# Three PSUM banks for the maximum strips, one for the PV sums, in an eight-core state-space, attention and expert kernel

## The chip, the cores and the metric

The kernel runs on one Trainium2 chip (trn2) as one program on 8 cores. A batch entry takes two cores, each with half of every tile's tokens. The metric is the device time in microseconds (us) of the slowest core. Engines are named as in the profile: PE is TensorE (PEld its weight loads), DVE is VectorE, ACT is ScalarE, POOL is GpSimd, SP is SyncE, which issues the transfers.

## The reference, cut to what matters

```python
h = _layernorm(x) * (1 + ca) + sa
x = x + ga * _L0_attn_ref(h, ...)            # state-space layer (SSM), chunked
h = _layernorm(x) * (1 + cb) + sb
x = x + gb * _L0_ffn_ref(h, ...)

def _L0_ffn_ref(x, ...):
    h = x + _attention(_rmsnorm(x, ln1_w), wq, wk, wv, wo)   # 16 heads of 8, 1024 keys
    return h + _moe(_rmsnorm(h, ln2_w), gate_w, w1, w2, w3)  # 8 experts, top 2

scores = jnp.einsum('bqhd,bkhd->bhqk', q, k) * scale
probs = jax.nn.softmax(scores, axis=-1)
out = jnp.einsum('bhqk,bkhd->bqhd', probs, v)
```

## The kernel before, in words

**PSUM.** One tensor `bank` of 8 banks of 128x512 fp32. In the attention stage banks 0 to 3 hold scores (two steps of two banks), banks 4 and 5 hold strips and all other small products in turn, banks 6 and 7 hold PV sums (`with_v`) of even and odd units. The experts (`up`, `down`) use 0 to 3, and 6 and 7.

**Softmax with a true row maximum.** Attention runs in 8 units: two halves of a core's tokens (256 queries each), four quads of 4 heads. Before a unit's scores can be made, the row maxima of all its scores have to be known. PE makes them in *strips*: a product of queries and keys, 512 columns wide, into a bank (`fill`, kind "s", L1330), and DVE reduces a strip to its row maxima (`read`, L1536). Units have 16 strips each, 128 in all. After a unit's last strip DVE splits the maxima into bf16 parts in a chain of five or six small operations (L1554 to L1566, semaphore `max_split`); PE adds them to the queries (kind "m", L1338 and L1340), DVE copies the result into `q` (L1570), and the unit's scores may start. Every product of this kind is an *entry* with a number in one order, `stream`; entry n goes to bank 4 + n % 2, and PE fills it once DVE has read entry n - 2. Other kinds are "o" (a unit's sums turned, L1345), "a" and "p" (the attention output and its projection, L1349 and L1354), "n" and "r" (norm and router, L1358 and L1362).

**Where the entries stand.** 48 strips (those of the first half's keys 0 to 767) are *early*: PE and DVE do them between steps of the last SSM tiles. Their places are written out by hand in `EARLY_RUNS`, in the same time scale as the SSM's steps; an engine runs whatever has the lower place first, in order. A first group after them (`first`: four strips of unit 0, two of unit 1, "m" 0, two more strips) waits for the last quarter of q and k, which goes through HBM: DVE L895 makes the last part, SP stores it (L397, L399) and loads it (L408, L409). The other entries are spread over the 64 steps of the attention loop.

**The attention loop.** Step n is a unit u = n // 8 and a block of 128 keys. PE: `scores(n)` (L1377), half the step's entries, `with_v(n - 2)` (L1392), the other half. ACT: the exponential of step n (L1488), and at n % 8 == 2 the copy of the sums of the unit before (`copy_o`, L1453). `with_v` needs `probs_ready` of its step and, where it opens a unit, its bank free. `scores(n)` needs the exponential of step n - 2. Then 16 expert steps (`up` L1405, `silus` L1473, `hide` L1615, `down` L1420, `add` L1627).

Each engine works through its own instructions in order; semaphores tie them together. The unit switch of the sums, before:

```python
if kt == 0:
    if u >= 2:
        pe.wait_ge(o_copied, u - 1)
```

Of the kernel before, what the change touches and what calls it, by code (L numbers as in the profile page):

```python
# [32 lines left out]
HEADS = 4  # L33
HALVES = 2
QUADS = AH // HEADS
UNITS = HALVES * QUADS
# [1091 lines left out]
def attention_and_experts(nc, ctx, bank, w, keep, ssm, out):  # L1128
# [12 lines left out]
    KT = NT  # L1141

    QT = OWN // P // HALVES
    COLS = QT * P
# [11 lines left out]
    LAG = 2  # L1156
    N = UNITS * KT
# [5 lines left out]
    q, k, v_pad = keep["q"], keep["k"], keep["v"]  # L1163
# [23 lines left out]
    o_sb = sb("o_sb", [P, 2, COLS])  # L1187
# [23 lines left out]
    strip_read = sem("strip_read")  # L1211
# [6 lines left out]
    o_copied = sem("o_copied")  # L1218
# [34 lines left out]
    placed = [(SPAN * i / len(later), entry) for i, entry in enumerate(later)]  # L1253
# [9 lines left out]
    number = {}  # L1263
    for entry in stream:
        if entry[0] not in ("norm", "share"):
            number[entry] = len(number)

    def at(place):

        return [entry for where, entry in placed if int(where) == place]  # L1270
# [36 lines left out]
    def fill(pe, entry):  # L1307

        MM, TR = nc.tensor.matmul, nc.tensor.transpose
        if entry not in number:  # L1310
            return
        kind, of = entry[0:2]
        n = number[entry]
        if n == 0:
            ssm["banks_read"](pe, (4, 5))
            pe.wait_ge(ssm["qk_loaded"][0], QK_LOADED)
            pe.wait_ge(ssm["qk_loaded"][1], QK_LOADED)
        if n == len(early):
            pe.wait_ge(ssm["qk_loaded"][3], QK_LOADED)
        if n >= 2:  # L1320
            pe.wait_ge(strip_read, n - 1)
        to = bank[:, 4 + n % 2, :]
        if kind == "s":
            r, t, heads = STRIPS[half_of(of)][entry[2]]
            begin, end = KEY_RANGES[half_of(of)][r]
            if n < len(early) and r == 1:
                pe.wait_ge(ssm["qk_loaded"][2], QK_LOADED)
            for i, h in enumerate(heads):
                _, pair, odd = heads_of(of)[h]
                last = MM(to[:, i * (end - begin):(i + 1) * (end - begin)],  # L1330
                          q[half_rows(odd), pair, queries(of, slice(t * P, (t + 1) * P))],
                          k[half_rows(odd), pair, begin:end], start=True, stop=True)
        elif kind == "m":

            pe.wait_ge(max_split, of + 1)
            for i in range(HEADS // 2):
                pair = of % QUADS * HEADS // 2 + i
                MM(to[:, i * COLS:(i + 1) * COLS], ident_h[:], q[:, pair, queries(of)], start=True, stop=False)  # L1338
                for t in range(QT):
                    last = MM(to[:, i * COLS + t * P:i * COLS + (t + 1) * P], max_rows[:, of % 2, t, i, :], ident_h[:],  # L1340
                              start=False, stop=(t == QT - 1))
        elif kind == "o":
            pe.wait_ge(o_copied, of + 1)
            for t in range(QT):
                last = TR(to[:, t * P:(t + 1) * P], o_sb[:, of % 2, t * P:(t + 1) * P], ident[:])  # L1345
        elif kind == "a":
            pe.wait_ge(strip_read, number["o", (of + 1) * QUADS - 1] + 1)
            for b in range(BOTH):
                last = TR(to[:, b * P:(b + 1) * P], attn[:, of * BOTH + b, :], ident[:])  # L1349
        elif kind == "p":  # L1350
            pe.wait_ge(experts_loaded, EXPERTS_LOADED)
            pe.wait_ge(strip_read, number["a", of] + 1)
            for b in range(BOTH):
                last = MM(to[:, b * D:(b + 1) * D], aT[:, b, :], wo[:], start=True, stop=True)  # L1354
        elif kind == "n":
            pe.wait_ge(n3_ready, of + 1)
            for b in range(BOTH):
                last = TR(to[:, b * P:(b + 1) * P], n3[:, b, :], ident[:])  # L1358
        elif kind == "r":
            pe.wait_ge(strip_read, number["n", of] + 1)  # L1360
            for b in range(BOTH):
                last = MM(to[:, b * NE:(b + 1) * NE], n3T[:, of, b, :], router[:], start=True, stop=True)  # L1362
        last.then_inc(strip_filled, 1)

    def tensor(pe):
        MM = nc.tensor.matmul

        def scores(n):
            u, kt = n // KT, n % KT
            if kt == 0:  # L1370
                pe.wait_ge(strip_read, number["m", u] + 1)
            if n >= 2:
                pe.wait_ge(probs_ready, n - 1)
            else:
                ssm["banks_read"](pe, (2 * n, 2 * n + 1))
            for h, pair, odd in heads_of(u):
                last = MM(bank[:, 2 * (n % 2) + odd, h // 2 * COLS:(h // 2 + 1) * COLS],  # L1377
                          k[half_rows(odd), pair, kt * P:(kt + 1) * P], q[half_rows(odd), pair, queries(u)],
                          start=True, stop=True)
            last.then_inc(scores_ready, 1)  # L1380

        def with_v(n):

            u, kt = n // KT, n % KT
            pe.wait_ge(probs_ready, n + 1)
            if kt == 0:
                if u >= 2:
                    pe.wait_ge(o_copied, u - 1)
                else:
                    ssm["banks_read"](pe, (6 + u,))  # L1390
            for h in range(HEADS):
                last = MM(bank[32 * h:32 * h + 32, 6 + u % 2, 0:COLS], v_pad[:, kt, u % QUADS * HEADS + h, :],  # L1392
                          probs[:, n % RING, slot_of(h), :], start=(kt == 0), stop=(kt == KT - 1))
            last.then_inc(pv_done, 1)

        def up(t, e):
            n = t * NE + e
            if n == 0:

                pe.wait_ge(probs_ready, N)  # L1400
            if n >= 2:
                pe.wait_ge(hidden_ready, n - 1)
            for m, ws in enumerate((w1, w3)):
                for i in range(KB):
                    last = MM(bank[:, 2 * m + n % 2, i * BOTH * P:(i + 1) * BOTH * P],  # L1405
                              ws[:, e, i * P:(i + 1) * P], n3T[:, t, :, :].rearrange("p b s -> p (b s)"),
                              start=True, stop=True)
                last.then_inc(up_ready, 1)

        def down(t, e):  # L1410
            n = t * NE + e
            pe.wait_ge(hidden_ready, n + 1)
            if n < 2:

                pe.wait_ge(o_copied, UNITS - 1 + n)
            else:
                pe.wait_ge(added, n - 1)
            for b in range(BOTH):
                for i in range(KB):
                    last = MM(bank[:, 6 + n % 2, b * D:(b + 1) * D], hidden[:, n % 2, i, b * P:(b + 1) * P],  # L1420
                              w2[:, e, i, :], start=(i == 0), stop=(i == KB - 1))
            last.then_inc(down_ready, 1)

        for entry in first:
            fill(pe, entry)
        for n in range(N):
            scores(n)
            todo = at(n)
            for entry in todo[:len(todo) // 2]:
                fill(pe, entry)  # L1430
            if n >= LAG:
                with_v(n - LAG)
            for entry in todo[len(todo) // 2:]:
                fill(pe, entry)
        for n in range(N - LAG, N):
            with_v(n)
        for n in range(STEPS * NE):
            up(*divmod(n, NE))
            if n:
                down(*divmod(n - 1, NE))  # L1440
            for entry in at(N + n):
                fill(pe, entry)
        down(STEPS - 1, NE - 1)

    def scalar(act):
        A = nc.scalar.activation

        def copy_o(u):
            act.wait_ge(pv_done, KT * (u + 1))
            if u >= 2:  # L1450

                act.wait_ge(strip_read, number["o", u - 2] + 1)
            nc.scalar.copy(o_sb[:, u % 2, :], bank[:, 6 + u % 2, 0:COLS]).then_inc(o_copied, 1)  # L1453

        def root(t):
            act.wait_ge(strip_read, number["p", t] + 1)
# [27 lines left out]
        for n in range(N):  # L1484
            act.wait_ge(scores_ready, n + 1)
            if n >= RING:
                act.wait_ge(pv_done, n - RING + 1)
            A(probs[:, n % RING, :, :].rearrange("p h s -> p (h s)"),  # L1488
              bank[:, 2 * (n % 2):2 * (n % 2) + 2, :].rearrange("p k s -> p (k s)"), ACT.Exp).then_inc(probs_ready, 1)
            if n % KT == LAG and n > KT:  # L1490
                copy_o(n // KT - 1)
            beside(n)
        copy_o(UNITS - 1)
# [10 lines left out]
    def read(dve, entry):  # L1504
# [24 lines left out]
            return  # L1529
        n = number[entry]  # L1530
        dve.wait_ge(strip_filled, n + 1)
        frm = bank[:, 4 + n % 2, :]
        if kind == "s":
            r, t, heads = STRIPS[half_of(of)][entry[2]]
            ranges = KEY_RANGES[half_of(of)]
# [265 lines left out]
```

## Time and profile before

| what | value |
|---|---|
| device time, median of 3 runs | 316.06 us (315.88 to 316.33) |
| the profiled execution, its own time | 316.94 us |
| its span on the slowest core, core 1 | 315.1 us |
| spans of the 8 cores | 308.5 to 315.1 us |
| granted TensorE clock, mean of core 1 | 0.831 |
| PE busy / DVE busy / ACT busy | 260.3 (83%) / 234.6 (74%) / 164.0 (52%) us |

The profiled execution took 0.88 us longer than the median run, and 1.8 us of its time lie outside the span. The page has a strip of 40 slices (7.88 us each) for every engine; the timeline gives single instructions; the chain follows what released what back from the last instruction. Times below are us from the start of core 1's span.

### The profile page before, as it was taken

The numbers are of one execution on the slowest core, as the hardware profiler recorded it, in microseconds if no ns is written. First come the engines' busy times: TensorE is split into PE (matmuls) and PEld (weight loads), VectorE is DVE, ScalarE is ACT, GpSimd is POOL, SyncE is SP. The second block draws the span as 40 slices with busy tenths as digits, with TensorE's granted clock in tenths as the row PEclk, the third lists the DMA queues.
The fourth block names the chain that finished last, engine by engine and source line by source line (L and its number), as shares of the span: only waits on it lengthen the run. The fifth ranks groups of instructions, "written<-read, shape, count | busy, mean of one in ns | idle before, by whom it ended". The sixth has DMA issues, their size and how long they took to land.

```text
span 315.1 us, 6563 instructions; the slowest of 8 cores (308.5 to 315.1 us)
## 1 busy us (share of the span) xinstructions
PE 260.3 (83%) x2512; PEld 149.6 (47%) x2512; DVE 234.6 (74%) x573; ACT 164.0 (52%) x293; POOL 60.3 (19%) x88
## 2 busy tenths in 40 slices
PE   1878695889777886868676799999999989999994
PEld 1646553757455443313221233333333334989993
DVE  3596979988698686697887868887888743557644
ACT  4555465286457553120310148878877878375220
POOL 9005168154607864000000000000000000000000
PEclk9965989587797995555555559999999999999999
DMA  5938010010015250104026700000000000000000
GB/s 121 234 81 147 1 16 2 0 15 2 2 14 141 68 142 7 31 25 112 10 75 184 327 0 3 2 0 3 2 0 2 2 0 2 1 2 0 20 0 17
DMA packets 26611, 14.28 MB, mean 45 GB/s; under 512 B 13300, under 2 KB 25204, under 8 KB 26196
## 3 DMA queue, kind: packets, MB, share of 16 engines
q1 hardware_dynamic: 26580, 13.86, 17.1%
q8 instruction: 20, 0.33, 0.4%
q14 instruction: 11, 0.09, 0.1%
HBM read 11.04 MB, written 3.60 MB: 46 GB/s over the span
## 4 chain that ended last, share of the span: by engine, by line
PE 42%; issue 16%; POOL 15%; DVE 15%; DMA 4%; ACT 3%; SPq 2%; DVEq 0%; POOLq 0%; ACTq 0%
PE bank L1392 9%; PE bank L1330 8%; PE bank L1405 8%; DVE row_max L1536 8%; POOL x_pad L620 7%; POOL x_to L630 5%; PE bank L1377 4%; PE bank L1420 4%; DMA k<-k_stack 2%; DMA x_all<-in_u 2%; POOL x_ds L625 2%; POOL x_dt L613 2%; DVE conv L763 2%; PE bank L1338 1%; PE bank L1345 1%
## 5 line engine op out<-in xcount | busy, mean ns | idle before, releaser
L1536 DVE TENSOR_REDUCE row_max<-bank 128x1 f32<-128x512 f32 (+1 forms) x128 | 82.9, 686 | 21.1 <-PE bank L1330 18.9
L1488 ACT ACTIVATE seg_mix<-bank 128x1024 f32<-128x1024 f32 x64 | 65.1, 1026 | 37.1 <-PE bank L1377 34.4
L1330 PE MATMUL bank<-k,q 64*128 64x512 bf16 (+1 forms) x160 | 55.2, 433 | 14.8 <-DVE row_max L1536 10.5
L1392 PE MATMUL bank<-seg_mix,v 128*32 128x256 f32 x512 | 41.8, 400 | 0.2 <-ACT seg_mix L1488 0.2
L1330 PEld LDWEIGHTS bank<-k,q 64*128 64x128 bf16 x160 | 12.9, 101 | 59.5 <-DVE row_max L1536 42.1
L1377 PE MATMUL bank<-q,k 64*128 64x256 bf16 x256 | 36.8, 283 | 0.0
L763 DVE SCALAR_TENSOR_TENSOR conv<-pre,conv_w,conv 128x256 f32<-128x256 f32 x48 | 24.2, 565 | 0.5 <-ACT conv L469 0.5
L1615 DVE TENSOR_TENSOR seg_rhs<-seg_rhs,bank 128x512 f32<-128x512 f32 x16 | 11.0, 687 | 17.3 <-ACT seg_rhs L1473 16.0
L1473 ACT ACTIVATE seg_rhs<-bank 128x512 f32<-128x512 f32 x16 | 9.6, 597 | 23.5 <-PE bank L1405 23.4
L620 POOL TENSOR_TENSOR x_pad<-rows,dt 32x256 f32<-32x256 f32 x32 | 21.0, 656 | 2.0
L1420 PEld LDWEIGHTS bank<-x_to,seg_rhs 128*128 128x128 f32 x128 | 16.6, 191 | 1.2 <-DVE seg_rhs L1615 0.3
L1392 PEld LDWEIGHTS bank<-seg_mix,v 128*32 128x32 f32 x512 | 10.3, 109 | 14.3 <-issue 10.4
L1420 PE MATMUL bank<-x_to,seg_rhs 128*128 128x128 f32 x128 | 17.0, 276 | 0.0
L1405 PE MATMUL bank<-n3T,x_pad 128*128 128x256 f32 x64 | 16.6, 383 | 0.0
L1377 PEld LDWEIGHTS bank<-q,k 64*128 64x128 bf16 x256 | 12.8, 96 | 7.7 <-ACT seg_mix L1488 1.2
L1405 PE MATMUL bank<-n3T,xc 128*128 128x256 f32 x64 | 16.4, 379 | 0.0
L630 POOL TENSOR_TENSOR x_to<-x_dt,decays 32x256 f32<-32x256 f32 (+2 forms) x24 | 16.1, 690 | 0.0
L636 POOL TENSOR_TENSOR state<-state,decays 128x256 f32<-128x256 f32 x8 | 5.6, 698 | 40.4 <-PE bank L1016 40.4
L809 DVE TENSOR_TENSOR seg_mix<-seg_mix,cb_block 128x512 f32<-128x512 f32 x16 | 11.7, 731 | 2.0 <-issue 1.2
L1405 PEld LDWEIGHTS bank<-n3T,xc 128*128 128x128 f32 x64 | 12.2, 190 | 1.6
L946 PE MATMUL bank<-hT,w_in 128*128 128x256 f32 x32 | 12.0, 528 | 0.0
L1405 PEld LDWEIGHTS bank<-n3T,x_pad 128*128 128x128 f32 x64 | 10.9, 191 | 1.2 <-issue 0.4
(204 smaller groups left out, 447.5 us busy)
## 6 DMA issues: line engine op xcount, KB each, us to landing
k<-k_stack SPq DMA_DIRECT2D x4, 512.0 KB, 6.0
q<-q_stack SPq DMA_DIRECT2D x4, 256.0 KB, 3.7
x_pad<-in_w_T SPq DMA_DIRECT2D x1, 1024.0 KB, 7.3
xc<-in_w_T SPq DMA_DIRECT2D x1, 1024.0 KB, 9.3
x_to<-in_w_T SPq DMA_DIRECT2D x1, 1024.0 KB, 11.8
seg_rhs<-in_neg_delta SPq DMA_DIRECT2D x4, 192.0 KB
k_stack<-qk_part SPq DMA_DIRECT2D x4, 192.0 KB, 2.7
x_all<-in_u_own SPq DMA_DIRECT2D x1, 512.0 KB, 5.9
```

Source lines behind the costliest of these rows:

```text
L620: last = POOL.tensor_tensor(x_pad[own, s, :, k * HP:(k + 1) * HP], x_rows[own], spread(dt[own, of, heads], HP), ALU.mult)
L630: last = POOL.tensor_tensor(as_heads(x_to[before, s, k, :]), as_heads(x_dt[before, s, :]), spread(decays[before, of, TO_BLOCK + k, heads], ...
L763: V.scalar_tensor_tensor(out=conv[:, n, :], in0=taps, scalar=conv_w[:, n, k:k + 1], in1=conv[:, n, :], op0=ALU.mult, op1=ALU.add).then_inc ...
L809: V.tensor_tensor(mix[:, n % RING, :].rearrange("p (h l) -> p h l", h=HALF), seg[:, n % RING, :].rearrange("p (h l) -> p h l", h=HALF), re ...
L946: last = MM(bank[:, at, j * G * P:(j + 1) * G * P], w_in[:, XBC0 + n * P:XBC0 + (n + 1) * P], hT[:], start=True, stop=True)
L1330: last = MM(to[:, i * (end - begin):(i + 1) * (end - begin)], q[half_rows(odd), pair, queries(of, slice(t * P, (t + 1) * P))], k[half_rows ...
L1377: last = MM(bank[:, 2 * (n % 2) + odd, h // 2 * COLS:(h // 2 + 1) * COLS], k[half_rows(odd), pair, kt * P:(kt + 1) * P], q[half_rows(odd), ...
L1392: last = MM(bank[32 * h:32 * h + 32, 6 + u % 2, 0:COLS], v_pad[:, kt, u % QUADS * HEADS + h, :], probs[:, n % RING, slot_of(h), :], start= ...
L1405: last = MM(bank[:, 2 * m + n % 2, i * BOTH * P:(i + 1) * BOTH * P], ws[:, e, i * P:(i + 1) * P], n3T[:, t, :, :].rearrange("p b s -> p (b ...
L1420: last = MM(bank[:, 6 + n % 2, b * D:(b + 1) * D], hidden[:, n % 2, i, b * P:(b + 1) * P], w2[:, e, i, :], start=(i == 0), stop=(i == KB - 1))
L1488: A(probs[:, n % RING, :, :].rearrange("p h s -> p (h s)"), bank[:, 2 * (n % 2):2 * (n % 2) + 2, :].rearrange("p k s -> p (k s)"), ACT.Exp ...
L1536: V.tensor_reduce(row_max[:, of, r, t * HEADS + heads.start:t * HEADS + heads.stop:heads.step], frm.rearrange("p (h s) -> p h s", h=len(he ...
```

## The change

Strips and the other entries go round three banks, 4, 5 and 7, each to the one whose last entry is oldest; an entry is filled once the entry that last lay in its bank has been read. Entries beside the expert steps use 4 and 5 alone, since `down` uses 6 and 7. All units' PV sums lie in bank 6: the first PV product of a unit waits for the copy of the unit before, and that copy stands one step earlier on ACT, at n % 8 == 1. The first two `down` steps wait for the last copy and for the last entry of bank 7.

```diff
+    def entry_read(engine, entry):
+        engine.wait_ge(strip_read, number[entry] + 1)
+
+    beside_experts = [entry for where, entry in placed if where >= N]
+    bank_of, filled_before, last_in = {}, {}, {4: None, 5: None, 7: None}
+    for entry in number:
+        free = [k for k in last_in if k != 7 or entry not in beside_experts]
+        at_bank = min(free, key=lambda k: -1 if last_in[k] is None else number[last_in[k]])
+        bank_of[entry], filled_before[entry], last_in[at_bank] = at_bank, last_in[at_bank], entry
...
-            ssm["banks_read"](pe, (4, 5))
+            ssm["banks_read"](pe, (4, 5, 7))
...
-        if n >= 2:
-            pe.wait_ge(strip_read, n - 1)
-        to = bank[:, 4 + n % 2, :]
+        if filled_before[entry] is not None:
+            entry_read(pe, filled_before[entry])
+        to = bank[:, bank_of[entry], :]
...
-                if u >= 2:
-                    pe.wait_ge(o_copied, u - 1)
+                if u:
+                    pe.wait_ge(o_copied, u)
                 else:
-                    ssm["banks_read"](pe, (6 + u,))
+                    ssm["banks_read"](pe, (6,))
             for h in range(HEADS):
-                last = MM(bank[32 * h:32 * h + 32, 6 + u % 2, 0:COLS], v_pad[:, kt, u % QUADS * HEADS + h, :],
+                last = MM(bank[32 * h:32 * h + 32, 6, 0:COLS], v_pad[:, kt, u % QUADS * HEADS + h, :],
...
-                pe.wait_ge(o_copied, UNITS - 1 + n)
+                pe.wait_ge(o_copied, UNITS)
+                entry_read(pe, last_in[7])
...
-            nc.scalar.copy(o_sb[:, u % 2, :], bank[:, 6 + u % 2, 0:COLS]).then_inc(o_copied, 1)
+            nc.scalar.copy(o_sb[:, u % 2, :], bank[:, 6, 0:COLS]).then_inc(o_copied, 1)
...
-            if n % KT == LAG and n > KT:
+            if n % KT == LAG - 1 and n > KT:
                 copy_o(n // KT - 1)
...
-        frm = bank[:, 4 + n % 2, :]
+        frm = bank[:, bank_of[entry], :]
```

## Rows read from the trace of the kernel before

**Rows 1.** The page, 40 slices: busy tenths of PE, granted clock in tenths.

```profile
PE   1878695889777886868676799999999989999994
...
PEclk9965989587797995555555559999999999999999
```

**Rows 2.** Windows: stage; busy time (count) of each engine, granted clock, DMA share, GB/s.

```profile
120.00:183.60 63.60, 46.79 (x248) 17.75 (x248) 49.08 (x99) 11.38 (x31) 1.74 (x3) 0.50 0.30 95
...
195.70:265.40 69.70, 66.85 (x766) 25.12 (x765) 52.24 (x122) 57.01 (x68) 0.00 (x0) 1.00 0.01 2
```

**Rows 3.** Line L1536: duration ns min/median/max; who waited for it (us, times).

```profile
L1536 DVE TENSOR_REDUCE row_max<-bank x128: 680/684/693, 123.5 to 253.3; 128x1 f32<-128x512 f32 x96, 128x2 f32<-128x512 f32 x32
...
  PEld bank L1330: 42.1, 63
```

**Rows 4.** Timeline 128 to 138.6: start, us, engine, line, operands, count, idle before.

```profile
128.71 0.61 PE L1330 MATMUL bank<-k,q 64*128 64x512 bf16 x2
...
129.35 7.65 DVE L1536 TENSOR_REDUCE row_max<-bank 128x1 f32<-128x512 f32 x11 [2.63 <-PE bank L1330]
...
130.10 1.20 PE L1330 MATMUL bank<-k,q 64*128 64x512 bf16 x2 [0.79 <-DVE row_max L1536]
...
135.66 0.60 PE L1330 MATMUL bank<-k,q 64*128 64x512 bf16 x1 [0.18 <-DVE row_max L1536]
...
136.20 1.08 PE L1044 MATMUL bank<-y_block,ident 128*32 128x64 f32 x32
```

**Rows 5.** Timeline of PE, 122.8 to 128.6: the third strip.

```profile
124.26 0.61 PE L1330 MATMUL bank<-k,q 64*128 64x512 bf16 x1 [0.79 <-DVE row_max L1536]
```

**Rows 6.** Timeline of PE, 141 to 149.5.

```profile
142.32 1.11 PE L1058 MATMUL bank<-own_order,y 128*128 128x128 f32 x4
...
146.15 0.60 PE L1330 MATMUL bank<-k,q 64*128 64x512 bf16 x1 [0.19 <-DVE row_max L1536]
146.68 2.07 PE L1068 MATMUL bank<-w_out_g,yT 128*128 128x128 f32 x8
```

**Rows 7.** Timeline of PE, 151.9 to 156.

```profile
153.44 1.20 PE L1330 MATMUL bank<-k,q 64*128 64x512 bf16 x2 [0.19 <-DVE row_max L1536]
154.57 0.69 PE L1076 MATMUL bank<-ident,n 128*128 128x128 f32 x2
```

**Rows 8.** The chain that ended last, 158 to 172: start, us, what.

```profile
161.57 0.48 DVE qk_part L895
...
164.63 6.49 DMA k<-k_stack
```

**Rows 9.** Timeline 171 to 184: each split's end, and the "m" product after it.

```profile
175.74 0.20 DVE L1566 TENSOR_TENSOR max_rows<-max_rest,max_rows 128x8 bf16<-128x8 f32 x1
...
176.57 0.39 PE L1338 MATMUL bank<-q,ident_h 128*128 128x256 bf16 x1 [1.32 <-DVE row_max L1536]
...
180.88 0.20 DVE L1566 TENSOR_TENSOR max_rows<-max_rest,max_rows 128x8 bf16<-128x8 f32 x1
...
181.71 0.39 PE L1338 MATMUL bank<-q,ident_h 128*128 128x256 bf16 x1 [0.90 <-DVE row_max L1536]
```

**Rows 10.** Timeline of PE in the loop: entries for which it sat idle.

```profile
208.12 0.44 PE L1345 MATMUL bank<-ident,o_sb 128*128 128x128 f32 x2 [0.61 <-DVE row_max L1536]
...
236.22 0.71 PE L1354 MATMUL bank<-wo,aT 128*128 128x128 f32 x4 [0.21 <-DVE row_max L1536]
...
238.71 0.39 PE L1330 MATMUL bank<-k,q 64*128 64x512 bf16 x1 [0.34 <-DVE h L1587]
...
255.23 0.27 PE L1338 MATMUL bank<-q,ident_h 128*128 128x256 bf16 x1 [1.25 <-DVE max_rows L1566]
```

**Rows 11.** Timeline at the switch from unit 2 to 3: exponentials, PV, copy.

```profile
212.59 3.24 ACT L1488 ACTIVATE seg_mix<-bank 128x1024 f32<-128x1024 f32 x3 [0.21 <-PE bank L1377]
...
215.87 0.64 PE L1392 MATMUL bank<-seg_mix,v 128*32 128x256 f32 x8
...
216.90 0.37 ACT L1453 COPY o_sb<-bank 128x256 f32<-128x256 f32 x1
```

## The prediction

> **What bounds the kernel now.** I read the page's 40 slices first [rows 1]: PE is near full from slice 24 on, but between slices 15 and 23 it stands at 6 to 8 tenths with the clock granted at 5 tenths (the lower level, 1.2 GHz). The windows then give two stages [rows 2]. From 120 to 183.6 us PE is busy 46.8 of 63.6 us and DVE 49.1, so neither is full and they must be waiting for each other. From 195.7 to 265.4 us PE is busy 66.9 of 69.7, DVE 52.2, ACT 57.0: PE is the bound, 2.8 us are left. The waits name the link: PE sat idle 42.1 us in 63 cases ahead of a strip, until a row maximum had been read [rows 3]. Some of that idle is real data (a maximum that is not there yet), some is only the bank. The two must be told apart case by case, since the change removes the second kind alone. I did that on core 1, the slowest.
>
> **Strips beside the SSM's tail: -3.9 us.** In the timeline at 128.71 to 136.27 us eleven strips follow each other [rows 4]. DVE takes 7.65 us for 11 reads, 0.695 each; with both banks full at the start PE fills the next pair only at 130.10, when the first read is over. One pair is a read (0.68, [rows 3]), a fill (0.61, [rows 4]) and two hand-overs of 0.05, together 1.39 us. Reads that find their strip ready start 0.61 us apart: in that same row the second of a pair always does (129.35, 129.96; a pair's two rows overlap). With a third bank a fill (0.61) lies beside the other two reads (1.2), so every read finds its strip. DVE saves 10 x 0.085 = 0.85 us here, and PE's last fill follows the eighth read, not the ninth, so that L1044 is no longer held.
> The same reading gives four more places, each a PE step of the SSM's tail standing behind a fill that waits for a bank:
> - The third strip at 124.26 waited for the first one's read; L1034, L1084, L1086 and L1092 stand behind it, and they hold up the eleven. It can start about 0.45 after the first pair: -0.9 [rows 5].
> - L1058 at 142.32 stands behind one strip that waited for its bank while ACT already had its operand ready at 141.73: -0.6 [rows 6].
> - L1068 at 146.68 stands behind three strips, the last one at 146.15. Earlier filling by one read (0.6) and the closer reads of the batch (2 x 0.085): -0.8 [rows 6].
> - L1076 at 154.57 stands behind four strips, its operand ready at 153.40 by ACT's rows; filling one read ahead and closer reads again: -0.8 [rows 7].
> Between these, the tail runs PE to DVE to ACT to PE in one chain up to L895 and the transfer of the last q and k, 161.57 to 171.12 us [rows 8]; nothing in it is tied to a fixed time. The third quarter's k lands at about 150.9, its first user is a strip at 157.55, so 4 us are in hand. During the transfer DVE reads 12 strips until 170.19, 0.9 us before the landing; with 0.61 in place of 0.695 each they end 1.0 earlier still, so the transfer goes on deciding. Sum: 0.9 + 0.85 + 0.6 + 0.8 + 0.8 = 3.95, taken as 3.9. Bounds: the eleven strips alone, 0.85, if the rest is taken back by waits that I don't see; 5.0, if the fill ahead (0.6) counts at all five places in full and the closer reads (0.085 each) of all 33 strips before L895 besides: 3.0 + 2.8, less the 0.8 by which these overlap.
>
> **From the landing to the first PV product: -1.6 us.** The split of unit 0 ends at 175.94, but "m" 0 starts at 176.57, since DVE reads the strip of two entries before only after the split [rows 9]. With three banks the strip that counts was read before the split: 0.63 off, and the split itself comes 0.25 earlier by the closer reads. "m" 1 shows the same once more, 181.71 against 181.08 [rows 9]: 0.63, and 0.1 from closer reads. Sum 1.6; bounds 0.8 (one of the two) and 1.7.
>
> **The loop: -2.3 us.** PE's rows of the loop, gone through one by one, have gaps of the bank's kind at 208.12 (0.61), at 236.22 and 238.71 (0.4 each, the gap in the row and its hand-over) [rows 10], at 246.77 and 223.24 (0.2 each), and some eight starts that come 0.06 late (0.5). "m" 3 in the first 12 us adds 0.3. The fourth row, 255.23, waits 1.25 us for `max_rows`, data: it stays. So 2.6 of bank waits, of which I take 2.3, as one or two will meet a late read. Bounds: 1.6 (what PE's idle of 2.8 leaves without the 1.25) and 2.9.
>
> **The PV sums in one bank: +2.7 us.** This is the added wait, and before does not show it. At the switch to unit 3, exponential 25 ends at 215.83, PV 24 starts at 215.87 and the copy took 0.37 [rows 11]. In the new order the copy can start at 215.83 (its sums were ready before), ends at 216.20, and with a hand-over of 0.05 PV 24 starts at 216.25: 0.38 late. Worked the same way the seven switches give 0.24, 0.44, 0.38, 0.45, 0 (PV 40 is late anyway, behind the projection at 236.22, [rows 10]), 0.45 and 0.71: 2.67. Behind the waiting product stand the half of the step's entries after it and the next scores; DVE and ACT wait for those. ACT has its next exponential at hand, as its scores stand ahead of the wait, so it starts 0.4 later and then gets the copy's 0.37 back. PE is the bound, so nothing of PE's loss is made up. Bounds: 1.1 (4 switches of 0.27, where bank waits that used to stand there go at the same time) and 3.6 (0.37 + 0.15 in all seven).
> The Trainium skill says in Perfetto Trace Analysis, Optimizing Tensor Performance, Matmuls, that independent groups of products should rotate through PSUM banks, so that one group's evacuation lies beside the next group's products. By that rule the strips' half is right and the sums' half is a step back, of a whole evacuation each time; by the rows that is 7 x 0.37 = 2.6, which changes the sum by nothing.
>
> **Edits with no cost.** Bank 7's last SSM use ends with `rows_ready` of tile 7, whose user L809 has run by 120, before the first strip at 122.87. The two first `down` steps stand behind 3.5 us of `up` products after the loop, and the last copy takes 0.37. The experts' entries are tied by data to each other, so two banks do.
>
> **Sum.** -3.9 - 1.6 - 2.3 + 2.7 = -5.1. The profiled execution would go from 316.94 to 311.8, and the median from 316.06 to 311.0 us.
>
> **Rivals.**
> *The strips' gain ahead of the transfer does not arrive* (chance 0.12): DVE's own order or the transfer sets the landing. For it: DVE is busy 49 of 63.6 us [rows 2]. Against it: L895 follows PE's L1092 by the chain [rows 8], and PE stood behind strips. It gives 316.06 - 0.85 - 1.6 - 2.3 + 2.7 = 314.0.
> *The clock moves with it* (0.12): core 1 has the lower level from 120 to 188 us, other cores go up between 179 and 186, each once scores and PV products run. With PE less idle, the higher level may come sooner, by up to 5 us. A PV step took 1.98 us at the lower and 1.11 at the higher level, 0.44 us per us: -2.2 at most, 308.8 to 311; it may also come later by as much as half of that, 312.
> *The single bank costs a step* (0.07, the slower side): if PV's wait holds the scores behind it and ACT runs dry, each switch costs a step of 1.11 us and the copy, 1.48; seven are 10.4, and the sum is 316.06 - 7.8 + 10.4 = 318.7. It decides from 1.11 us per switch on (7.8 / 7). Against it: ACT has 12.7 us of room in the loop [rows 2].
> *The third bank buys nothing* (0.04): if DVE is the bound wherever strips are dense, only the copy's wait is left, 318.8. Against it stand the pairs of 1.39 us [rows 4].
>
> **How the numbers follow.** Forecast 0.65 at 311.0, with its own range 309 to 312.8. The measurement tells 0.2%, 0.6 us, from no change. Forecast, clock and first rival end below 315.4, but for 0.01 at the edge; the two slower rivals hold 0.11, of which 0.01 lies near no change: faster 0.88, same 0.02, slower 0.10. The range 308.4 to 314.4 takes in the forecast, the clock's case and the first rival.
>
> **What would show it.** Right: the eleven reads take 6.8 us, not 7.65; from the first strip to the end of L895 core 1 needs 35.3 us, not 39.2; "m" 0 starts within 0.1 of its split's end; the seven PV products that open a unit start 0.4 after the exponential at n % 8 == 1; the copy's line shows up as a releaser of L1392. Wrong: reads of strips still 0.69 apart, L895 no earlier, or gaps ahead of L1392 of a whole microsecond.

## The result, and the profile after

The changed kernel takes 308.59 us (median of 5 runs) against 316.33 us of the kernel before, run beside it: the ratio is 0.976, 95% interval 0.973 to 0.979, a gain of 7.7 us where 5.1 were forecast. (Ratios and their intervals leave out executions in which one die as a whole ran at a lower clock, here one of the changed kernel's five, while the medians are over all executions; without that one it would be 308.16 us.) The profiled execution took 308.59 us against 316.94, its span 306.8 us on core 6 against 315.1 on core 1.

The page of the kernel after, its first line, 40 slices of PE and clock, and the group of the PV products (columns as in [rows 1]; for the group: busy us, mean ns, idle us ahead of it and its releaser):

```profile
span 306.8 us, 6563 instructions; the slowest of 8 cores (301.5 to 306.8 us)
...
PE   1858699597677976878785699999999889999994
...
PEclk9995769779899897755555579999999999999999
...
L1404 PE MATMUL bank<-seg_mix,v 128*32 128x256 f32 x512 | 41.7, 399 | 2.4 <-ACT o_sb L1466 2.2
```

The stretch at the lower clock has become a slice shorter, and ahead of the PV products a new releaser stands, the copy of the sums (L1466). The windows of the kernel after, for the stages of [rows 2] (same columns; the second runs from the start of PV 8, the ninth PV product, to the start of PV 63, the last):

```profile
120.00:176.60 56.60, 43.06 (x248) 17.30 (x248) 46.93 (x99) 11.04 (x30) 1.52 (x2) 0.53 0.34 106
...
188.42:257.05 68.63, 64.93 (x762) 25.04 (x762) 51.46 (x122) 56.84 (x67) 0.00 (x0) 1.00 0.01 2
```

Against [rows 2] the loop's stretch is 1.1 us shorter, and the way it got shorter is a surprise: PE's idle time there *rose* from 2.85 (69.70 - 66.85) to 3.70 us (68.63 - 64.93), and its busy time fell by 1.9 us for the same products. More on that below.

The reads of strips (now L1549, a read still 0.68 us), and who waited for them, where [rows 3] had 42.1 us in 63 cases:

```profile
L1549 DVE TENSOR_REDUCE row_max<-bank x128: 678/682/693, 123.2 to 244.2; 128x1 f32<-128x512 f32 x96, 128x2 f32<-128x512 f32 x32
...
  PEld bank L1342: 32.1, 56
```

Where the time went, from marks in the timelines of the slowest core of each kernel (us; within each kernel the eight cores agree within 0.1 in the third, seventh and eighth rows):

| stretch | before | after | difference | forecast |
|---|---|---|---|---|
| start to first strip | 122.87 | 122.60 | -0.3 | 0 |
| first strip to the end of L1044 | 14.40 | 11.31 | -3.1 | -1.7 |
| end of L1044 to the end of L895 | 24.76 | 22.79 | -2.0 | -2.2 |
| end of L895 to the first read after the landing | 9.87 | 9.59 | -0.3 | 0 |
| that read to the first PV product | 11.73 | 10.32 | -1.4 | -1.6 |
| first to ninth PV product (PV 0 to PV 8) | 12.04 | 11.82 | -0.2 | -0.1 |
| PV 8 to PV 63, the last | 69.70 | 68.63 | -1.1 | +0.4 |
| last PV product to the end | 49.77 | 49.75 | 0 | 0 |
| sum | 315.15 | 306.80 | -8.3 | -5.1 |

(Forecast: the term "m" 3, 0.3, and the first switch, 0.24, stand in the sixth row, the rest of the loop's terms in the seventh: -2.0 + 2.43.) Two rows deviate, the second and the seventh. The experiments are about them.

**The mechanisms, in rows.** Timeline of the kernel after, the eleven strips of [rows 4] (126.94 to 132.83 us):

```profile
126.94 0.60 PE L1342 MATMUL bank<-k,q 64*128 64x512 bf16 x3
...
127.37 6.67 DVE L1549 TENSOR_REDUCE row_max<-bank 128x1 f32<-128x512 f32 x11 [1.12 <-PE bank L1342]
...
128.71 0.39 PE L1342 MATMUL bank<-k,q 64*128 64x512 bf16 x1 [0.21 <-DVE row_max L1549]
...
129.91 3.00 PE L1342 MATMUL bank<-k,q 64*128 64x512 bf16 x5 [0.21 <-DVE row_max L1549]
...
132.83 1.08 PE L1044 MATMUL bank<-y_block,ident 128*32 128x64 f32 x32
```

Eleven reads take 6.67 us in place of 7.65: 0.60 apart (10 x 0.60 + 0.68), so every read finds its strip; the fills come one by one, 0.6 apart, and not in pairs 1.39 apart. L1044 starts 5.46 us after the first of the reads, in [rows 4] 6.85.

The chain that ended last, kernel after, around the transfer of [rows 8]:

```profile
156.23 0.47 DVE qk_part L895
...
159.28 6.21 DMA k<-k_stack
```

From the first strip (122.60) to the end of L895 (156.70) it is 34.1 us, where the forecast had 35.3 and before had 39.2. And the two "m" products of [rows 9], timeline of the kernel after:

```profile
169.92 0.20 DVE L1579 TENSOR_TENSOR max_rows<-max_rest,max_rows 128x8 bf16<-128x8 f32 x1
...
170.26 0.37 PE L1350 MATMUL bank<-q,ident_h 128*128 128x256 bf16 x1 [1.43 <-DVE max_rows L1579]
...
174.70 0.37 PE L1350 MATMUL bank<-q,ident_h 128*128 128x256 bf16 x1 [1.01 <-DVE max_rows L1579]
```

"m" 0 starts 0.14 after its split has ended (170.12), in [rows 9] 0.63; its releaser is now the split (L1579), no longer a strip's read. What the switch of units costs, the timeline of the kernel after at the same switch as [rows 11]:

```profile
204.68 3.24 ACT L1501 ACTIVATE seg_mix<-bank 128x1024 f32<-128x1024 f32 x3
...
207.81 0.37 ACT L1466 COPY o_sb<-bank 128x256 f32<-128x256 f32 x1
...
208.32 0.64 PE L1404 MATMUL bank<-seg_mix,v 128*32 128x256 f32 x8 [0.36 <-ACT o_sb L1466]
```

The exponential ahead of the copy (n = 25) ends at 207.92; the opening product's first weights are loaded from 208.29: 0.37 after it, and the step took 1.50 us in place of 1.11 (steps are taken between the starts of these weight loads).

### The profile page after: what moved, and what is told of

Its sections match the earlier page's. It is cut to its first block, busy times and chain, and to the rows that moved or that the text cites. A ratio compares the mean times of both kernels' runs of the same rounds, so it can differ in the third digit from the quotient of the medians.

```text
span 306.8 us, 6563 instructions; the slowest of 8 cores (301.5 to 306.8 us)
## 1 busy us (share of the span) xinstructions
PE 252.2 (82%) x2512; PEld 148.1 (48%) x2512; DVE 232.3 (76%) x573; ACT 163.9 (53%) x293; POOL 60.5 (20%) x88
## 4 chain that ended last, share of the span: by engine, by line
PE 40%; issue 18%; POOL 16%; DVE 14%; DMA 4%; ACT 4%; SPq 2%; DVEq 0%; POOLq 0%; ACTq 0%
PE bank L1404 10%; PE bank L1417 8%; POOL x_pad L620 7%; DVE row_max L1549 7%; PE bank L1342 6%; POOL x_to L630 5%; PE bank L1389 5%; PE bank L1433 4%; DMA k<-k_stack 2%; DMA x_all<-in_u 2%; POOL x_ds L625 2%; POOL x_dt L613 2%; ACT seg_mix L1501 2%; DVE conv L763 1%; SPq L363 1%
## 5 line engine op out<-in xcount | busy, mean ns | idle before, releaser
L1549 DVE TENSOR_REDUCE row_max<-bank 128x1 f32<-128x512 f32 (+1 forms) x128 | 81.0, 685 | 17.3 <-PE bank L1342 17.0
L1342 PE MATMUL bank<-k,q 64*128 64x512 bf16 (+1 forms) x160 | 50.8, 426 | 9.1 <-DVE row_max L1549 6.3
L809 DVE TENSOR_TENSOR seg_mix<-seg_mix,cb_block 128x512 f32<-128x512 f32 x16 | 11.7, 729 | 1.5 <-ACT cb_block L500 0.7
L946 PE MATMUL bank<-hT,w_in 128*128 128x256 f32 x32 | 11.4, 508 | 0.0
```

Of the source, the lines that this page charges most:

```text
L809: V.tensor_tensor(mix[:, n % RING, :].rearrange("p (h l) -> p h l", h=HALF), seg[:, n % RING, :].rearrange("p (h l) -> p h l", h=HALF), re ...
L946: last = MM(bank[:, at, j * G * P:(j + 1) * G * P], w_in[:, XBC0 + n * P:XBC0 + (n + 1) * P], hT[:], start=True, stop=True)
L1549: V.tensor_reduce(row_max[:, of, r, t * HEADS + heads.start:t * HEADS + heads.stop:heads.step], frm.rearrange("p (h s) -> p h s", h=len(he ...
```

## The experiments

All diffs are against the changed kernel. "Stretch" is PV 8 to PV 63: it ran at the higher clock, and within a kernel the cores agree within 0.1 us (but for two cores of one kernel, named there), so it tells tenths of a microsecond where whole times don't. Kernels sent together share the runs of the kernel before.

**One part at a time: the third bank ahead of the loop only.** The loop as before (PV sums in banks 6 and 7 in turn, strips in two banks); only the strips of `early` and `first` may take bank 7.

```diff
-        free = [k for k in last_in if k != 7 or entry not in beside_experts]
+        free = [k for k in last_in if k != 7 or entry in early + first]
...
-                if u:
-                    pe.wait_ge(o_copied, u)
+                if u >= 2:
+                    pe.wait_ge(o_copied, u - 1)
+                elif u:
+                    entry_read(pe, last_in[7])
...
-                last = MM(bank[32 * h:32 * h + 32, 6, 0:COLS], ...
+                last = MM(bank[32 * h:32 * h + 32, 6 + u % 2, 0:COLS], ...
...
-            if n % KT == LAG - 1 and n > KT:
+            if n % KT == LAG and n > KT:
```

> Bank 7 takes entries only ahead of the loop (the 48 early strips and the first group); in the loop all is as before: banks 4 and 5 for entries, 6 and 7 for PV sums, the copy at n % 8 == 2. My theory: nearly all of the gain lies ahead of the loop; the loop of the changed kernel, 68.6 us from PV 8 to PV 63, goes back to 69.7, so 308.6 + 1.1 = about 309.7, and from the first strip to the end of L895 it takes 33 to 34 us as in the changed kernel. Rival (the loop is where the banks pay): 313 or more.

Measured: 309.66 us (before 315.94; ratio 0.979, 0.973 to 0.984), stretch 69.70, as before; the first read after the landing to the first PV product 10.83. So most of the gain, 6.3 us by the medians, comes from ahead of the loop, where I had forecast 3.9 + 1.6.

**The other part: loop only.** `early` and `first` keep two banks, the loop and the single PV bank as changed.

```diff
-        free = [k for k in last_in if k != 7 or entry not in beside_experts]
+        free = [k for k in last_in if k != 7 or entry not in early + first + beside_experts]
```

> The reverse: entries ahead of the loop use banks 4 and 5 alone, in the loop they go round 4, 5 and 7 and the PV sums share bank 6. My theory: PV 8 to PV 63 takes 68.6 us as in the changed kernel, all ahead of it as before, so 316.3 - 1.1 = about 315.2 us. Rival (the loop is where the banks pay): 311 or less.

Measured: 314.25 us (ratio to 315.94: 0.9925, 0.989 to 0.996), stretch 68.63, landing to the first PV product 11.22. By the medians the two parts, -6.3 and -1.7, add up to 8.0, by the ratios to 9.1 (6.7 and 2.4), where the whole brings 7.7; the intervals of the parts, 1.8 and 1.2 us to either side, take that in. The stretches say it more closely: the loop's is as in the changed kernel here (68.63), and as in the kernel before in the run above (69.70). The gain of the "m"s is shared: 0.9 of it comes with the entries ahead of the loop (11.73 to 10.83), 0.5 with those of the loop (11.73 to 11.22).

**The single PV bank alone.** Strips in banks 4 and 5 only, bank 7 empty: the price without what it buys.

```diff
-        free = [k for k in last_in if k != 7 or entry not in beside_experts]
+        free = [k for k in last_in if k != 7]
...
-                entry_read(pe, last_in[7])
```

> The cost half alone: entries use banks 4 and 5 everywhere, all PV sums lie in bank 6 and the copy stands at n % 8 == 1. My theory: each switch but one costs 0.2 to 0.7 us, 2.6 in all, nothing else moves: 316.3 + 2.6 = 318.9 us, PV 8 to PV 63 at 72.2. Rival 1 (the wait is hidden by strip waits that stand there anyway): below 317. Rival 2 (a switch costs a whole step): 325 or more.

Measured: 318.04 us (ratio to 315.94: 1.0063, 1.0041 to 1.0084), stretch 71.53, 1.83 above before. With the change's own stretch the third bank is therefore worth 71.53 - 68.63 = 2.90 us beside a single PV bank. The price came out 0.6 below the 2.4 forecast for six switches. One switch shows why: timeline of this kernel, core 6, at unit 2:

```profile
204.28 0.64 PE L1404 MATMUL bank<-seg_mix,v 128*32 128x256 f32 x8 [0.35 <-ACT o_sb L1465]
...
206.81 0.44 PE L1357 MATMUL bank<-ident,o_sb 128*128 128x128 f32 x2 [0.24 <-DVE row_max L1548]
```

The 0.35 for the copy is there, but the idle ahead of the next "o", 0.61 in [rows 10], has shrunk to 0.24: DVE read on while PE waited. At this switch 0.37 of the price comes out of a bank wait that would have come anyway, the most of the missing 0.6; my lower bound for the switches had this case in it, my middle did not.

**The copy one exponential later.** The order of the kernel before (copy after the exponential n % 8 == 2) under the new wait.

```diff
-            if n % KT == LAG - 1 and n > KT:
+            if n % KT == LAG and n > KT:
```

> The changed kernel with the copy left where it was before, behind the exponential of n % 8 == 2. My theory: the opening PV product then waits for one more exponential of 1.03 us, and as PE is the bound nothing is made up: 7 x 1.03 = 7.2, about 315.8 us. Rival (ACT's room in the loop takes the place of the copy up): within 1 us of 308.6.

Measured: 316.81 us (ratio to 315.94: 1.0025, 1.0002 to 1.0049), stretch 75.33 (76.8 on two cores, whose granted clock fell to 0.50 for a moment within it, on core 7 from 229.7 to 233.1 us), 6.7 above the changed kernel. Its timeline, core 6, at the same switch as above:

```profile
207.83 0.37 ACT L1466 COPY o_sb<-bank 128x256 f32<-128x256 f32 x1
...
208.34 0.64 PE L1404 MATMUL bank<-seg_mix,v 128*32 128x256 f32 x8 [1.47 <-ACT o_sb L1466]
```

The opening product sits idle 1.47 us in place of 0.36, the step is 2.62 and not 1.51. This is my slower rival, a switch that costs a step of 1.11 and the copy, and it occurs exactly when the copy stands behind one exponential more. The line that the change moves by one step is what keeps the gain: without it the whole gain is gone.

**Two copies.** A second copy of the same sums into a spare tile, ahead of the real one: it prices the wait.

```diff
+    spare = sb("spare", [P, UNITS, COLS])
...
+            nc.scalar.copy(spare[:, u, :], bank[:, 6, 0:COLS])
             nc.scalar.copy(o_sb[:, u % 2, :], bank[:, 6, 0:COLS]).then_inc(o_copied, 1)
```

> The changed kernel with every copy of the sums made twice on ACT (the first one into a spare buffer). If PE really waits for the copy at a switch, each second copy of 0.37 us is a wait more, but for the fifth switch, which has 0.4 in hand: 6 x 0.37 = 2.2, about 310.8 us, and PV 8 to PV 63 goes from 68.6 to 70.5. Rival (the switch's wait is the exponential or the hand-over, not the copy): no change, as ACT has 12 us of room in the loop.

Measured: 309.59 us (before 316.11; ratio 0.977, 0.970 to 0.985), stretch 70.01: +1.38 for the six copies in it, not 1.9. ScalarE's rows, core 1:

```profile
207.40 0.37 ACT L1467 COPY spare<-bank 128x256 f32<-128x256 f32 x1
207.65 0.39 ACT L1468 COPY o_sb<-bank 128x256 f32<-128x256 f32 x1
```

The second starts 0.25 after the first, which lasts 0.37, and the switch step went from 1.51 to 1.79: 0.28 each, at five of six switches (the sixth, unit 5, is late behind the projection). What the second copy adds on ScalarE (0.25) comes out again on PE (0.28): that is what a wait on the path looks like.

**No copies.** PV's wait for the copy, and the copies themselves, are gone; leaves out the attention output of seven of the eight units (a constant takes its place). The products that turn the sums ("o") no longer wait for a copy either. It shows the loop without the price of the single bank.

```diff
-                if u:
-                    pe.wait_ge(o_copied, u)
-                else:
+                if not u:
                     ssm["banks_read"](pe, (6,))
...
-            if n % KT == LAG - 1 and n > KT:
-                copy_o(n // KT - 1)
```

> The changed kernel without the first seven copies and without PV's wait for them; the turned sums of those units come from a buffer of ones, so the attention output of seven units is left out. It shows the loop with three banks and no cost of the switch. My theory: the switches cost 2.5 us of the changed kernel, so about 306.0 us and PV 8 to PV 63 at 66.3: the third bank then took 3.4 us off this stretch, where I had counted 2.0. Rival (the switches' waits stand in the place of waits for reads, and cost little): 308 or more.

Measured: 305.15 us (before 316.11; ratio 0.962, 0.953 to 0.971), stretch 66.18. So the switches cost 68.63 - 66.18 = 2.45 us in the stretch, and 0.19 at the first (its step is 1.30 against 1.11): 2.64, where 2.67 was forecast. Step by step the two kernels differ by more than 0.01 us only at the openings and at the step behind each, so nothing else that this edit takes away has a part in it. And the third bank is worth 69.70 - 66.18 = 3.52 us there, where I had 2.0. The window of this kernel for that stretch:

```profile
187.90:254.08 66.18, 64.59 (x763) 24.88 (x762) 51.41 (x122) 55.66 (x61) 0.00 (x0) 1.00 0.01 2
```

Against [rows 2]: idle 2.85 to 1.59, busy 66.85 to 64.59. Only 1.26 of the 3.52 us was idle time; 2.26 lay in PE's *busy* time, with the same 762 products starting in the stretch.

**What that busy time was.** Timeline of PE in the kernel before, and below it one row of its weight loads (PEld):

```profile
230.39 0.39 PE L1330 MATMUL bank<-k,q 64*128 64x512 bf16 x1
230.40 0.60 PE L1377 MATMUL bank<-q,k 64*128 64x256 bf16 x4
230.99 0.39 PE L1330 MATMUL bank<-k,q 64*128 64x512 bf16 x1
231.30 0.64 PE L1392 MATMUL bank<-seg_mix,v 128*32 128x256 f32 x8
...
230.98 0.09 PEld L1330 LDWEIGHTS bank<-k,q 64*128 64x128 bf16 x1 [0.27 <-DVE row_max L1536]
```

Strips and scores both contract over 64 rows and run beside each other when one of each kind is at hand: the first strip lies on top of the scores (230.39 and 230.40). The second should, but its bank was not free: its weight load waited for the read of a strip (0.27, the last row). It starts 0.60 later and has PE to itself. The step took 1.48 us, 0.37 more than a full one. PE's own rows show no idle time for it. The weight load's row does name the wait, but such a wait alone says little: the first strip's load, at 230.39, shows 0.41 of the same kind, and that strip lost nothing. It is the longer step that tells. The same step in the kernel after:

```profile
222.81 0.39 PE L1342 MATMUL bank<-k,q 64*128 64x512 bf16 x1
222.81 0.49 PE L1389 MATMUL bank<-q,k 64*128 64x256 bf16 x3
223.04 0.38 PE L1342 MATMUL bank<-k,q 64*128 64x512 bf16 x1
223.14 0.27 PE L1389 MATMUL bank<-q,k 64*128 64x256 bf16 x1
223.34 0.64 PE L1404 MATMUL bank<-seg_mix,v 128*32 128x256 f32 x8
```

Both strips lie beside scores (222.81 to 223.41), and PV 36 (223.34) starts 1.11 after PV 35. Other steps that shrank, taken the same way: 1.37 to 1.11 (up to PV 43), 1.76 to 1.48 (up to PV 47, 0.2 of it the idle time that I had counted), 1.84 to 1.11 (up to PV 41, 0.34 of it the idle time in [rows 10]; the step behind it grew by 0.18). For these I have the lengths alone; the lost place is shown in rows at PV 36.

**Fills ahead of the wait.** At a unit's opening step all strips of the step stand ahead of the waiting product, not half of them.

```diff
+            ahead = len(todo) if n > LAG and n % KT == LAG else len(todo) // 2
-            for entry in todo[:len(todo) // 2]:
+            for entry in todo[:ahead]:
```

> The changed kernel, but in a step whose PV product opens a unit PE makes all entries of the step ahead of that product. A strip takes PE 0.22 us in the loop, which then lies in the wait: 6 x 0.22 = 1.3 less, about 307.3 us, PV 8 to PV 63 at 67.5. Rival (the wait moves behind the strip, as the strip waits for DVE's read): no change.

Measured: 306.14 us (before 316.11; ratio 0.967, 0.960 to 0.974), stretch 67.47: of the 2.45 us of the switches 1.16 are won back by work that lay behind the wait.

**The next scores ahead of the wait as well.** Beside that, the scores of n + 1 are issued ahead of the opening product (with the fills as in the diff above).

```diff
+            opens = n > LAG and n % KT == LAG
+            if n <= LAG + 1 or n % KT != LAG + 1:
+                scores(n)
-            scores(n)
...
+            if opens:
+                scores(n + 1)
             with_v(n - LAG)
```

> As the kernel with the entries first, and besides the next step's scores ahead of the product that opens a unit: 0.22 + 0.32 us of PE's work lie in the wait of 0.4. If nothing else waits for that product, the switch costs nothing: about 306.2 us and PV 8 to PV 63 at 66.4. Rival (the scores wait for the exponential that the copy waits for too, and PV is only later): 307.3 or more.

Measured: 305.84 us (before 316.11), the median of 304.67, 304.67, 307.01 and 324.88, too far apart for a ratio; stretch 65.43: below the kernel without copies (66.18), so it does more than hide the copies' wait. Timeline, core 6, at a switch:

```profile
203.70 0.67 PE L1389 MATMUL bank<-q,k 64*128 64x256 bf16 x5
...
203.82 0.37 ACT L1471 COPY o_sb<-bank 128x256 f32<-128x256 f32 x1
...
203.97 0.11 PEld L1389 LDWEIGHTS bank<-q,k 64*128 64x128 bf16 x4 [0.28 <-ACT seg_mix L1506]
...
204.33 0.64 PE L1404 MATMUL bank<-seg_mix,v 128*32 128x256 f32 x8
```

The first product of the row at 203.70 is the last of the step's own scores; the other four, with weights from 203.97 on, are the next step's. PE runs them while ScalarE copies, and the opening product shows no idle time ahead of it. But their weight load waited 0.28 for the exponential, so at this switch the rival is right in part: from PV 23 to PV 26 it takes 3.89 us, and 3.69 in the kernel without copies. The gain over that kernel lies at other switches (PV 31 to PV 34: 3.45 against 3.69). Why the whole stretch is 0.75 below I did not test; the kernel without copies keeps half of the strips behind the opening product, so more strips ahead may be part of it.

**The same, timed in five rounds**, together with the next three.

> The kernel with entries and the next scores ahead of the opening product once more, for a closer time: 305.8 us, 1% below the changed kernel's 308.6, with PV 8 to PV 63 at 65.4 on every core. If the switch is no longer the bound, nothing of it but 0.1 to 0.5 us a switch is left.

Measured: 304.44 us (before 315.74; ratio 0.965, 0.961 to 0.969), stretch 65.42. It beats the changed kernel's ratio of 0.976 by 0.011, 3.5 us, and the intervals do not touch.

**Which strips ahead of the loop bring the gain, and the clock.** Three kernels on the base of the first (loop as before). Only `early` has the third bank:

```diff
-        free = [k for k in last_in if k != 7 or entry in early + first]
+        free = [k for k in last_in if k != 7 or entry in early]
```

> Bank 7 takes the 48 early strips alone; the first group after the transfer and the loop are as in the kernel before. It parts the gain ahead of the loop: with the first group too it was 309.7 us, and from the landing's first read to PV 0 10.83 us in place of 11.73. My theory: that stretch goes back to 11.7, so 309.7 + 0.9 = 310.6 us. Rival (the gain beside the tail shifts the landing, and the first group hardly matters): 309.7.

Measured: 309.62 us (before 315.74; ratio 0.981, 0.978 to 0.984), landing to the first PV product 11.73, as before: the 0.9 us of `first` are gone from this stretch as expected, though the time as a whole, 309.62 against 309.66, does not show it (its intervals are wider than 0.9).

All but the first 14 strips (`early[14:] + first`):

> Bank 7 takes early strips from the fifteenth on and the first group; the first three and the eleven use banks 4 and 5, and the loop is as before. My theory: from the first strip to the end of L1044 it takes 11.6 to 14.4 us as before, not 9.9 to 11.3; cores whose lower clock lasts through this stretch come back, and the slowest core pays for them: 309.7 + 2.5 = about 312.2 us. Rival (the tail waits for something else there): 310.

Measured: 313.04 us (ratio 0.990, 0.986 to 0.994). And the first 14 alone (`early[:14]`):

> The reverse: bank 7 takes the first 14 early strips alone. My theory: the stretch to L1044 as in the changed kernel, 9.9 to 11.3 us on every core, none with the lower clock from 118 to 180 us; all behind it as before: 316.1 - 2.5 = 313.6 us. If the long lower clock comes from the fills' waits in these 14 strips, no core of this kernel shows it, and one in three of the kernel with the first 14 in two banks does. Rival (the clock has nothing to do with it): as many such cores in both.

Measured: 313.12 us (ratio 0.991, 0.988 to 0.994). Each is worth some 2.6 us; the sum, 5.3, is 1 us less than both at once brought by the medians, which the intervals allow. For the later strips that is about what I had counted (0.6 + 0.8 + 0.8 as far as L895, measured 2.3 in the kernel with those alone, and 0.9 at "m" 0). For the first 14 it is more than the 0.9 + 0.85 that I had. Windows 122 to 130 us of single cores show what I missed (columns as in [rows 2]; the clock is the third number from the end). Kernel before, core 0 and then its slowest, core 1:

```profile
122.00:130.00 8.00, 6.18 (x82) 2.50 (x81) 7.07 (x13) 1.29 (x4) 0.00 (x0) 0.87 0.12 32
...
122.00:130.00 8.00, 6.53 (x81) 3.56 (x79) 3.72 (x8) 1.77 (x5) 0.99 (x2) 0.50 0.01 3
```

Kernel after, the slowest core, 6:

```profile
122.00:130.00 8.00, 6.80 (x85) 3.54 (x83) 5.61 (x11) 1.77 (x5) 0.72 (x1) 0.71 0.11 32
```

Core 1 before has the lower clock (0.50, 1.2 GHz) throughout; no core after does. From 130 to 155 us the cores of these two kernels are all at the lower level, 0.50 to 0.51, so it is about the stretch before that. I went through the 14 profiles for cores whose lower level, once it had begun between 117 and 121 us, held for at least 37 us without a rise. With two banks for the first 14 strips (the kernel before, loop only, single PV bank alone, not the first 14) these are 3, 1, 4 and 2 of 8 cores, 10 of 32. With three banks for them (the ten other kernels) none of 80; the longest such stretch there lasts 6.8 us. Counted among the cores alone whose level fell between 117 and 121 us it is 10 of 19 against none of 45. The eleven reads show both effects. Not the first 14, core 1, lower clock:

```profile
129.93 7.64 DVE L1550 TENSOR_REDUCE row_max<-bank 128x1 f32<-128x512 f32 x11 [2.63 <-PE bank L1342]
```

First 14 alone, core 5:

```profile
127.66 6.67 DVE L1550 TENSOR_REDUCE row_max<-bank 128x1 f32<-128x512 f32 x11 [1.12 <-PE bank L1342]
```

From the first strip to the end of L1044 a core at the lower clock needs 14.4 us with two banks and one at the higher 11.5 to 12.0; with three banks it is 9.9 to 11.4 on every core. The whole is set by the slowest core, so the change is worth 1.7 us on a core at the higher clock and 3.1 in the maximum over cores.

## Why the prediction was right, and where not

**Strips beside the SSM's tail, -3.9: mechanism right, measured -5.1.** The eleven reads (6.67, forecast 6.8), L1044 no longer held, L1058, L1068 and L1076 earlier all came as read from [rows 4 to 7]; from L1044 to L895 it is 2.0 where the three terms gave 2.2. The step that failed is the size of the first two terms (0.9 + 0.85). I worked them out on the slowest core, at its clock, and took that clock as given; in fact 1.7 was right for a core at the higher clock, and the other 1.4 is a lower level that the slowest cores no longer held from 118 us on. My clock rival had this effect in the wrong place: it looked at where the level rises at the start of the loop (179 to 186 us), not at the first strips. There nothing moved: on the slowest core the level rises 4.4 us after PV 0 before and 4.3 after. That the lower level stays longer where two banks hold the strips up is shown as an association, 10 of 32 cores against 0 of 80, and reproduced by moving those 14 strips alone; how the chip comes to it was not tried, and stays open, as does how much of the 1.4 is the level alone and how much the waits that it makes longer.

**Landing to first PV, -1.6: right, measured -1.4.** The releaser of the "m" changed from a read to the split, 0.14 behind its end and not quite the 0.1 expected.

**The loop's bank waits, -2.3: this step failed, measured -3.5 in the stretch where I had 2.0.** I counted gaps, bounded the sum by PE's idle time (2.8 less the 1.25 that is data), and took busy time as fixed work. Most of the gain, 2.26 of 3.52, was in busy time, of which I had counted only the starts that come 0.06 late (0.5). At PV 36 the rows show how: a held strip lost its place beside the scores, and PE's row shows no wait. The 1.3 us gap ahead of "m" 7 stayed, as [rows 10] had it: the kernel after still waits 1.3 us there for `max_rows`.

**PV sums in one bank, +2.7: right, measured 2.64** by the kernel without copies, 0.37 to 0.38 us after the exponential at six of seven switches. It was worked out from the durations in [rows 11], and two kernels bear the mechanism out: a second copy comes out again on PE, and a later copy costs what the slower rival named (1.48; a step of 2.62 is 1.51 over a plain one of 1.11). Beside that term I had weighed a rule of the Trainium skill (Perfetto Trace Analysis, Optimizing Tensor Performance, Matmuls: rotate independent groups through banks). The trace agrees: without the rotation a whole evacuation stands at a switch, 0.38 us. The last version shows the other way out: one bank, with the next group's scores put beside the evacuation.

**Rivals.** The strips' gain arrived in full, so the first rival falls. The single bank costs a step only with the copy one exponential later. That the third bank buys nothing is refuted by 71.53 against 68.63. The clock did move, in another place than I had said. (One reading under the edits with no cost was off and without effect: the last L809 ends at 120.8 us, not by 120, still before the first strip.) The forecast's deficit of 3.2 us in the profiled pair is 1.2 from the strips ahead, 1.7 from the loop, and 0.6 from the start and the transfer, which no step of the change touches, less 0.2 at the landing.

## What to carry to other kernels

A shared buffer can cost PE more than the gaps in its own rows: where small products of two kinds can run side by side, look for a step longer than its neighbours with no idle in it, compare busy time with that of an undisturbed step, and see whether a weight load waited there. If a producer must wait for an evacuation, count what stands behind it in its queue; putting the next scores and all the step's strips ahead of the wait was worth another 3.2 us in the loop, nearly as much as the third bank brings there. And where the end is set by the slowest of several cores at different clocks, work the stage out on a core of each level, not on the slowest alone.

## What the runs showed of the hardware that was not expected

- A copy on ScalarE starts before the recorded end of the activation ahead of it: kernel after, the exponentials from 204.68 last 3.24 us (to 207.92), the copy starts at 207.81. Two copies in a row start 0.25 apart, each 0.37 to 0.39 long. By the Trainium skill (ScalarE: Activation LUTs, What ACT_TABLE_LOAD costs) back-to-back activations overlap by about 93 ns; the trace comes near it, with 0.11 behind the exponential and 0.12 for two copies.
- With three banks the eleven reads take 6.66 to 6.67 us, though fills of 0.39 (higher clock) and of 0.60 (lower) stand among them; with two banks they take 7.06 to 7.65, so only there does TensorE's clock reach VectorE's pace.
- A strip that stands alone after the scores adds 0.37 us to a step of 1.11, though its own duration, 0.39, is the same in both places.
- The lower clock level, once begun between 117 and 121 us, held 37 us or longer on 10 of 32 cores with two banks for the first 14 strips, and on none of 80 with three.
